# Moving a row scale behind a weight product and four small loads ahead of the large ones, in a two-sided adjacency kernel

## The chip, the core and the metric

The kernel runs on one core of a Trainium2 chip. TensorE (PE; PEld is its weight load), VectorE (DVE), ScalarE (ACT), GpSimd (POOL) and SyncE (SP, which here only issues transfers) run side by side and meet at semaphores. The metric is the device time of one execution in microseconds; lower is better.

## What is computed

```python
h = relu(layernorm(x))                       # x: 5120 x 64, no affine part
u = par_u[0]*par_u[1] * (diag_u[:, None] * h[:2048] @ W_u) + h[:2048]
i = par_i[0]*par_i[1] * (diag_i[:, None] * h[2048:] @ W_i) + h[2048:]
e = concatenate([u, i])                      # 5120 x 64
g = adj @ (adj.T @ e)                        # adj: 5120 x 5120, float32
out = x + layernorm(g) * gamma + beta + h
```

`adj` is 105 MB and is read once. Everything is float32.

## The kernel before

`adj` is cut into 10 panels `p` of 512 columns, and each panel into 10 groups `g` of 512 rows. One transfer of 1 MB brings one group (`natural(p, g)`, L259 to L261). For each panel, `sum_t(p, g)` (L695) adds the group's part of `t = adj.T @ e`: 4 products, which the trace shows as 8 matmuls. When all ten groups are in, `t` is folded and turned: ACT copies one half (`take_odd`, L429), DVE adds the other and transposes (`turn_t`, L587), ACT spreads the result into `t_rep` with 8 copies (`repeat_t`, L435 and L445) and into `t_own` with 4 more. DVE meanwhile transposes groups 0 to 7 in place (`turn`, L574). Then `sum_main(p)` (L735, 256 matmuls) and `sum_rest(p)` (L709, 16 matmuls) add the panel's part of `g`. Groups 8 and 9, called REST, live elsewhere: ACT (`move`, L412) and POOL (L347) first copy them to `rest_kept`, and DVE turns them there (`turn_rest`, L579). In panel 0 the first five of ACT's copies stand ahead of `take_odd(0)` in ACT's order, and they wait until both REST groups have landed.

On PE the order is written out. The prologue makes `e` in five units `u` of 1024 rows. For each unit, before the change: `mean`, `centre` (DVE), `squares` (ACT), `square_sum` (DVE), `root` (ACT), `norm` (DVE: a reciprocal and a multiply of the whole unit), `relu` (ACT), `turn_ego` (PE transposes), `egoT_copy` (ACT), `times_W` (PE), `e_rows` (DVE: the product times the diagonal, plus the relu's rows). `sum_t(0, g)` needs unit `g // 2`. `keep_up(n)` runs n dummy products on an identity matrix. After the prologue come `sum_t(0, 5..9)`, then `sum_t(1, 0..3)`, `sum_main(0)`, `sum_rest(0)`, `sum_t(1, 4..9)`, and from panel 1 on all sums of panel `p + 1` ahead of `sum_rest(p)` and `sum_main(p)`.

SP issues the loads in this order: units 0, 1 and 2 of `x` (`load_x`, 256 KB each), `natural(0, 0)`, the four 16 KB loads of W into a block-diagonal tile (L270), then `natural(0, 1)`, unit 3, `natural(0, 2)`, unit 4, `natural(0, 3)` and on in the order of use. The first 20 groups have room of their own; from then on a load waits for a buffer that PE, ACT and POOL have finished with.

Of the kernel before, what the change touches and what calls it, by code (L numbers as in the profile page):

```python
# [5 lines left out]
def gnn_layer_kernel(nc, x, adj, W_u, diag_u, par_u, W_i, diag_i, par_i, gamma, beta, out):  # L6
# [10 lines left out]
    P = 128  # L17
# [40 lines left out]
    with ctx:  # L58
# [6 lines left out]
        def sem(name):  # L65
            return ctx.enter_context(nc.semaphore(name))
# [41 lines left out]
        rooted = sem("rooted")  # L108
        normed = sem("normed")
        root_warmed = sem("root_warmed")  # L110
# [80 lines left out]
        def ego_rows(u):  # L191
            return EGO[:, u * BANK:(u + 1) * BANK]

        diag_rows = rest_kept[0:GROUPS, 7 * BANK:8 * BANK]

# [57 lines left out]
        def _(sp):  # L253
# [10 lines left out]
            load_x(1)  # L264
            load_x(2)
            natural(0, 0)
            sp.wait_ge(w_zeroed, 1)
            for s, Wm in enumerate((W_u, W_i)):
                for half in range(2):
                    sp.dma_start(w_blk[half * D:(half + 1) * D, s, half * D:(half + 1) * D], Wm[:, :]).then_inc(w_in, 16)  # L270
            natural(0, 1)
            load_x(3)
# [106 lines left out]
        def _(act):  # L379
# [22 lines left out]
            def relu(u):  # L402
                act.wait_ge(normed, u + 1)
                nc.scalar.activation(ego_rows(u), ego_work(u % 2), ACT.Relu).then_inc(ego_ready, 1)

# [29 lines left out]
            def repeat_t(p):  # L435
# [16 lines left out]
                last.then_inc(own_ready, 1)  # L452

            squares(0)
            root(0)
            squares(1)
            relu(0)
            egoT_copy(0)
            root(1)
            squares(2)  # L460
            relu(1)
            take_diag()
            egoT_copy(1)
            root(2)
            squares(3)
            relu(2)
            egoT_copy(2)
            root(3)
            squares(4)
            relu(3)  # L470
            root(4)
            egoT_copy(3)
            relu(4)
            egoT_copy(4)
            move(0)
# [51 lines left out]
        def _(dve):  # L527
# [14 lines left out]
            def centre(u):  # L542
                if u >= 2:
                    dve.wait_ge(ego_ready, u - 1)
                nc.vector.tensor_tensor(rows64(ego_work(u % 2)), unit(x_sb, u), per_row(stats[:, u, 1, :]),
                                        ALU.add).then_inc(centred, 1)
# [5 lines left out]
            def norm(n):  # L552
                dve.wait_ge(rooted, n + 1)
                link(nc.vector.reciprocal(stats[:, n, 4, :], stats[:, n, 3, :]))
                c = rows64(ego_work(n % 2))
                nc.vector.tensor_tensor(c, c, per_row(stats[:, n, 4, :]), ALU.mult).then_inc(normed, 1)

# [5 lines left out]
            def e_rows(u):  # L563
                dve.wait_ge(y_ready, u + 1)
                y = rows64(h_ps[u][:, :])
                scaled = rows64(ego_work(6))
                if u:
                    dve.wait_ge(e_ready, u)
                else:
                    dve.wait_ge(diag_ready, 1)  # L570
                link(nc.vector.tensor_tensor(scaled, y, per_row(diag_sb[:, u * UB:(u + 1) * UB]), ALU.mult))
                nc.vector.tensor_tensor(unit(e_sb, u), rows64(ego_rows(u)), scaled, ALU.add).then_inc(e_ready, 1)
# [22 lines left out]
            centre(0)  # L595
            mean(1)
            square_sum(0)
            centre(1)
            norm(0)
            scale_diag()  # L600
            mean(2)
            square_sum(1)
            centre(2)
            norm(1)
            square_sum(2)
            e_rows(0)
            mean(3)
            centre(3)
            norm(2)
            e_rows(1)  # L610
            mean(4)
            square_sum(3)
            centre(4)
            norm(3)
            e_rows(2)
            square_sum(4)
            norm(4)
            turn(0, 0)
            e_rows(3)
            turn(0, 1)  # L620
# [50 lines left out]
        def _(pe):  # L671
            def turn_ego(u):
                pe.wait_ge(ego_ready, u + 1)
                for j in range(RB):
                    last = nc.tensor.transpose(h_ps[u][:, j * P:(j + 1) * P],
                                               ego_rows(u)[:, j * P:(j + 1) * P], ident[:, :])
                last.then_inc(ego_turned, 1)
# [80 lines left out]

            keep_up(22)
            turn_ego(0)  # L760
            pe.wait_ge(w_in, 16 * 4)
            keep_up(4)
            times_W(0)
            turn_diag()
            keep_up(2)
            turn_ego(1)
            keep_up(3)
            times_W(1)
            keep_up(2)
            sum_t(0, 0)  # L770
            turn_ego(2)
            sum_t(0, 1)
            times_W(2)
            sum_t(0, 2)
            turn_ego(3)
            sum_t(0, 3)
            times_W(3)

# [7 lines left out]

            for g in range(4):
                sum_t(1, g)
            sum_main(0)
            sum_rest(0)  # L790
            for g in range(4, GROUPS):
                sum_t(1, g)
# [50 lines left out]
```

## Time and profile before

| | us |
|---|---|
| median of 3 runs | 386.07 (385.49 to 386.42) |
| time of the profiled execution | 387.03 |
| its span, first to last instruction | 385.2 |
| PE busy in the span | 372.3 (97%) |
| DVE, ACT, POOL busy | 266.6, 175.6, 102.4 |

The profiled execution took 1.8 us more than its span, and 0.96 us more than the median of the runs. All times in rows are microseconds from the start of the span unless marked ns. "Lnnn" is a line of the kernel; an arrow `out<-in` names tiles. What stands in brackets at the end of a row is how long the engine sat idle just before, and what released it. The fp32 products run as several matmuls each, so counts of matmuls are twice those of the code here.

### The profile page before, as it was taken

The page shows a single profiled execution, that of the slowest core. Times are in us where ns is not written, and L with a number is a line of the kernel's source. Part 1 is how long each engine was busy: PE and PEld are TensorE (multiplying, and loading weights), DVE is VectorE, ACT ScalarE, POOL GpSimd, SP SyncE. Part 2 cuts the span into 40 slices and gives each one's busy share as a digit, 9 for nine tenths or more (in the row PEclk, how much of TensorE's full clock was granted, in tenths as well). Part 3 has the DMA queues.
Part 4 walks back from the last instruction along what each step waited for, and adds up shares of the span by engine and source line. Part 5 has one row for each costly group of instructions (what it writes and reads, how often), then busy time and mean ns, then how long its engine had stood idle before and what let it go on. Part 6 is the DMA issues. An engine that isn't in the chain of part 4 may idle for free.

```text
span 385.2 us, 8280 instructions
## 1 busy us (share of the span) xinstructions
PE 372.3 (97%) x3730; PEld 143.9 (37%) x3730; DVE 266.6 (69%) x183; ACT 175.6 (46%) x248; POOL 102.4 (27%) x105
## 2 busy tenths in 40 slices
PE   7999799999999999999999999999999999999992
PEld 7743133333333343333334333332333343334451
DVE  5999858999678837854992787478358927860445
ACT  3532940870843366064508514460644176039232
POOL 1002930732800260053008003400620070044004
PEclk9999999999999999999999999999999999999997
DMA  7999999999389929975993999399669929700004
GB/s 260 380 387 386 386 386 386 387 380 387 139 288 389 386 77 388 388 272 187 382 387 141 339 387 365 110 381 386 220 223 388 386 103 372 277 2 3 3 2 136
DMA packets 56283, 108.16 MB, mean 281 GB/s; under 512 B 2478, under 2 KB 5038, under 8 KB 56248
## 3 DMA queue, kind: packets, MB, share of 16 engines
q1 hardware_dynamic: 55776, 107.42, 76.5%
q8 instruction: 29, 0.48, 0.5%
q10 hardware_dynamic: 472, 0.22, 0.2%
q14 instruction: 6, 0.05, 0.0%
HBM read 106.32 MB, written 1.31 MB: 279 GB/s over the span
## 4 chain that ended last, share of the span: by engine, by line
PE 82%; SPq 8%; DMA 7%; DVE 1%; issue 1%; ACT 0%
PE two_ps L745 36%; PE two_ps L704 35%; PE two_ps L715 9%; DMA sets<-in_adj_dram 7%; SPq L261 7%; PE two_ps L729 1%; SPq L257 1%; SPq L270 1%; DVE x_sb L667 0%; DVE sets L650 0%; DVE sets L638 0%; ACT sets L501 0%; DVE stats L647 0%; DVE stats L643 0%
## 5 line engine op out<-in xcount | busy, mean ns | idle before, releaser
L577 DVE STREAM_TRANSPOSE sets<-sets 128x2048 f32<-128x2048 f32 x80 | 177.8, 2278 | 28.1 <-PE two_ps L704 28.1
L704 PE MATMUL two_ps<-sets,e_sb 128*64 128x512 f32 x656 | 146.9, 595 | 3.2 <-DMA sets<-in_adj_dram 3.2
L348 POOL COPY rest_kept<-rest 32x1024 f32<-32x1024 f32 x72 | 74.6, 1036 | 210.9 <-PE two_ps L715 207.2
L745 PE MATMUL two_ps<-sets,t_rep 32*64 32x512 f32 x2304 | 125.9, 589 | 0.0
L584 DVE STREAM_TRANSPOSE rest_kept<-rest_kept 128x2048 f32<-128x2048 f32 x20 | 45.0, 2288 | 70.5 <-POOL rest_kept L348 50.4
L421 ACT ACTIVATE rest_kept<-rest 32x1024 f32<-32x1024 f32 x72 | 75.9, 1054 | 35.4 <-PE two_ps L715 34.6
L704 PEld LDWEIGHTS two_ps<-sets,e_sb 128*64 128x64 f32 x656 | 45.1, 137 | 98.5 <-issue 85.6
L745 PEld LDWEIGHTS two_ps<-sets,t_rep 32*64 32x64 f32 x2304 | 50.3, 132 | 74.9 <-issue 74.1
L445 ACT ACTIVATE t_rep<-tT_sb 32x512 f32<-32x512 f32 x72 | 45.2, 628 | 42.0 <-PE two_ps L745 39.4
L433 ACT ACTIVATE tT_sb<-two_ps 64x512 f32<-64x512 f32 x10 | 5.9, 594 | 82.8 <-PE two_ps L704 82.8
L715 PE MATMUL two_ps<-rest_kept,t_own 128*64 128x512 f32 x160 | 36.4, 594 | 0.0
L704 PE MATMUL two_ps<-rest,e_sb 128*64 128x512 f32 x144 | 32.4, 592 | 0.0
L715 PEld LDWEIGHTS two_ps<-rest_kept,t_own 128*64 128x64 f32 x160 | 11.2, 137 | 22.9 <-issue 22.8
L704 PEld LDWEIGHTS two_ps<-rest,e_sb 128*64 128x64 f32 x144 | 10.3, 137 | 20.6 <-issue 20.6
L348 POOL COPY rest_kept<-sets 32x1024 f32<-32x1024 f32 x8 | 8.3, 1036 | 34.5 <-DMA sets<-in_adj_dram 34.1
L451 ACT ACTIVATE t_own<-t_rep 32x256 f32<-32x256 f32 x36 | 14.9, 415 | 0.6
L745 PE MATMUL two_ps<-sets 32*64 32x512 f32 x256 | 13.9, 587 | 0.0
L421 ACT ACTIVATE rest_kept<-sets 32x1024 f32<-32x1024 f32 x8 | 8.4, 1054 | 8.5 <-DMA sets<-in_adj_dram 8.4
L757 PE MATMUL two_ps<-ident 128*128 128x128 f32 x66 | 10.1, 313 | 2.0 <-POOL ident L325 1.8
L375 POOL TENSOR_TENSOR x_sb<-x_sb,sets 128x512 f32<-128x512 f32 x4 | 5.0, 1268 | 25.1 <-DVE sets L650 25.1
L757 PEld LDWEIGHTS two_ps<-ident 128*128 128x128 f32 x66 | 9.3, 225 | 2.2 <-POOL ident L325 1.8
L745 PEld LDWEIGHTS two_ps<-sets 32*64 32x64 f32 x256 | 5.7, 132 | 8.0 <-issue 8.0
(52 smaller groups left out, 113.9 us busy)
## 6 DMA issues: line engine op xcount, KB each, us to landing
sets<-in_adj_dram SPq DMA_DIRECT2D x82, 1024.0 KB, 14.1
rest<-in_adj_dram SPq DMA_DIRECT2D x18, 1024.0 KB, 7.6
x_sb<-in_x_dram SPq DMA_DIRECT2D x5, 256.0 KB, 4.5
out_dram<-x_sb SPq DMA_DIRECT2D x9, 128.0 KB, 1.8
out_dram<-x_sb ACTq DMA_DIRECT2D x1, 128.0 KB, 2.0
sets<-in_L_gnn_W_u_dram SPq DMA_DIRECT2D x2, 16.0 KB, 5.3
sets<-in_L_gnn_W_i_dram SPq DMA_DIRECT2D x2, 16.0 KB, 5.0
gamma_sb<-in_L_gnn_ln_gamma_dram ACTq DMA_DIRECT2D x1, 32.0 KB, 5.3
```

The lines of the kernel that those rows point to most:

```text
L261: sp.dma_start(nat_rows(p, g), src.rearrange("(p r) c -> p r c", p=P)).then_inc(landed(p, g), 16)
L348: pool.tensor_copy(dst, src).then_inc(moved_pool, 1)
L421: last = nc.scalar.activation(dst, src, ACT.Copy)
L433: nc.scalar.activation(tT_sb[:, :], tT_ps[p % 2][D:2 * D, :], ACT.Copy).then_inc(odd_taken, 1)
L445: last = nc.scalar.activation(reps(p)[a * Q:(a + 1) * Q, :, dh * Q:(dh + 1) * Q], tT_sb[dh * Q:(dh + 1) * Q, :].rearrange("c (k d) -> c k ...
L451: last = nc.scalar.activation(t_own[part, :, :], reps(p)[part, a * SUB:(a + 1) * SUB, :], ACT.Copy)
L577: nc.vector.transpose(tile, tile).then_inc(turned, 1)
L584: last = nc.vector.transpose(part, part)
L704: last = nc.tensor.matmul(tT_ps[p % 2][half * D:(half + 1) * D, :], e_sb[:, g * RB + r, :], nat_rows(p, g)[:, r, :], start=(g == 0 and r < ...
L715: last = nc.tensor.matmul(h_ps[PAIRS - 1][half * D:(half + 1) * D, :], t_own[:, b, :], tile[:, :, b * Q:(b + 1) * Q], start=(p == 0 and b ...
L745: last = nc.tensor.matmul(h_ps[a][j * D:(j + 1) * D, :], reps(p)[part, q * SUB + b, :], set_rows(p, j)[part, :, column:column + Q], start= ...
L757: nc.tensor.matmul(spare_ps[:, 0:P], ident[:, :], ident[:, :], start=True, stop=True)
```

## The change

- `relu` is now taken of the centred rows before they are scaled, and written to a tile of its own (`clipped_rows`). PE transposes these, and W multiplies them.
- `norm` makes the reciprocal of the root, multiplies it with the scaled diagonal into `row_scale` (128x8), and scales the clipped rows into `ego_rows`, which the sum with `x`, and `e_rows`, still read.
- `e_rows` scales the product by `row_scale` instead of the diagonal.
- The four loads of W are issued after units 0 and 1 of `x` and ahead of unit 2 and of `natural(0, 0)`.
- The order of the prologue on ACT, DVE and PE is another; 22 `keep_up` products stand where 33 stood.
- `sum_t(1, 3)` is done after `sum_rest(0)` instead of ahead of `sum_main(0)`.

```diff
@@ -106,7 +106,8 @@
         squared = sem("squared")
         summed = sem("summed")
         rooted = sem("rooted")
-        normed = sem("normed")
+        clipped = sem("clipped")
+        row_scale = sem("row_scale")
         root_warmed = sem("root_warmed")
         ego_ready = sem("ego_ready")
         ego_turned = sem("ego_turned")
@@ -191,6 +192,10 @@
         def ego_rows(u):
             return EGO[:, u * BANK:(u + 1) * BANK]
 
+        def clipped_rows(u):
+            k = 6 + u % 2
+            return EGO[:, k * BANK:(k + 1) * BANK]
+
         diag_rows = rest_kept[0:GROUPS, 7 * BANK:8 * BANK]
 
         FREE = sets[:, set_slot(LAST - 2, 1), :]
@@ -262,12 +267,12 @@
 
             load_x(0)
             load_x(1)
-            load_x(2)
-            natural(0, 0)
             sp.wait_ge(w_zeroed, 1)
             for s, Wm in enumerate((W_u, W_i)):
                 for half in range(2):
                     sp.dma_start(w_blk[half * D:(half + 1) * D, s, half * D:(half + 1) * D], Wm[:, :]).then_inc(w_in, 16)
+            load_x(2)
+            natural(0, 0)
             natural(0, 1)
             load_x(3)
             natural(0, 2)
@@ -400,8 +405,12 @@
                 nc.scalar.activation(ego_work(4 + u % 2), h_ps[u][:, :], ACT.Copy).then_inc(egoT_ready, 1)
 
             def relu(u):
-                act.wait_ge(normed, u + 1)
-                nc.scalar.activation(ego_rows(u), ego_work(u % 2), ACT.Relu).then_inc(ego_ready, 1)
+
+                act.wait_ge(centred, u + 1)
+                if u >= 2:
+                    act.wait_ge(ego_turned, u - 1)
+                    act.wait_ge(ego_ready, u - 1)
+                nc.scalar.activation(clipped_rows(u), ego_work(u % 2), ACT.Relu).then_inc(clipped, 1)
 
             def take_diag():
                 act.wait_ge(diag_turned, 1)
@@ -451,27 +460,27 @@
                     last = nc.scalar.activation(t_own[part, :, :], reps(p)[part, a * SUB:(a + 1) * SUB, :], ACT.Copy)
                 last.then_inc(own_ready, 1)
 
+            relu(0)
             squares(0)
+            relu(1)
+            egoT_copy(0)
             root(0)
             squares(1)
-            relu(0)
-            egoT_copy(0)
+            take_diag()
+            egoT_copy(1)
+            relu(2)
             root(1)
             squares(2)
-            relu(1)
-            take_diag()
-            egoT_copy(1)
+            egoT_copy(2)
+            relu(3)
             root(2)
             squares(3)
-            relu(2)
-            egoT_copy(2)
+            egoT_copy(3)
+            relu(4)
             root(3)
             squares(4)
-            relu(3)
+            egoT_copy(4)
             root(4)
-            egoT_copy(3)
-            relu(4)
-            egoT_copy(4)
             move(0)
             for p in range(1, LAST):
                 if p > 1:
@@ -541,7 +550,7 @@
 
             def centre(u):
                 if u >= 2:
-                    dve.wait_ge(ego_ready, u - 1)
+                    dve.wait_ge(clipped, u - 1)
                 nc.vector.tensor_tensor(rows64(ego_work(u % 2)), unit(x_sb, u), per_row(stats[:, u, 1, :]),
                                         ALU.add).then_inc(centred, 1)
 
@@ -552,8 +561,13 @@
             def norm(n):
                 dve.wait_ge(rooted, n + 1)
                 link(nc.vector.reciprocal(stats[:, n, 4, :], stats[:, n, 3, :]))
-                c = rows64(ego_work(n % 2))
-                nc.vector.tensor_tensor(c, c, per_row(stats[:, n, 4, :]), ALU.mult).then_inc(normed, 1)
+                if n == 0:
+                    dve.wait_ge(diag_ready, 1)
+                nc.vector.tensor_tensor(stats[:, n, 0, :], stats[:, n, 4, :], diag_sb[:, n * UB:(n + 1) * UB],
+                                        ALU.mult).then_inc(row_scale, 1)
+                dve.wait_ge(clipped, n + 1)
+                nc.vector.tensor_tensor(rows64(ego_rows(n)), rows64(clipped_rows(n)), per_row(stats[:, n, 4, :]),
+                                        ALU.mult).then_inc(ego_ready, 1)
 
             def scale_diag():
                 dve.wait_ge(diag_in, 16 * 4)
@@ -566,9 +580,9 @@
                 scaled = rows64(ego_work(6))
                 if u:
                     dve.wait_ge(e_ready, u)
-                else:
-                    dve.wait_ge(diag_ready, 1)
-                link(nc.vector.tensor_tensor(scaled, y, per_row(diag_sb[:, u * UB:(u + 1) * UB]), ALU.mult))
+                dve.wait_ge(row_scale, u + 1)
+                link(nc.vector.tensor_tensor(scaled, y, per_row(stats[:, u, 0, :]), ALU.mult))
+                dve.wait_ge(ego_ready, u + 1)
                 nc.vector.tensor_tensor(unit(e_sb, u), rows64(ego_rows(u)), scaled, ALU.add).then_inc(e_ready, 1)
 
             def turn(p, g):
@@ -594,29 +608,29 @@
             mean(0)
             centre(0)
             mean(1)
+            centre(1)
+            scale_diag()
             square_sum(0)
-            centre(1)
+            mean(2)
+            centre(2)
+            square_sum(1)
             norm(0)
-            scale_diag()
-            mean(2)
-            square_sum(1)
-            centre(2)
+            e_rows(0)
             norm(1)
+            mean(3)
+            e_rows(1)
             square_sum(2)
-            e_rows(0)
-            mean(3)
             centre(3)
+            mean(4)
             norm(2)
-            e_rows(1)
-            mean(4)
+            e_rows(2)
             square_sum(3)
             centre(4)
             norm(3)
-            e_rows(2)
+            e_rows(3)
+            turn(0, 0)
             square_sum(4)
             norm(4)
-            turn(0, 0)
-            e_rows(3)
             turn(0, 1)
             e_rows(4)
             for g in range(2, SET_GROUPS + 2):
@@ -670,10 +684,10 @@
         @block.tensor
         def _(pe):
             def turn_ego(u):
-                pe.wait_ge(ego_ready, u + 1)
+                pe.wait_ge(clipped, u + 1)
                 for j in range(RB):
                     last = nc.tensor.transpose(h_ps[u][:, j * P:(j + 1) * P],
-                                               ego_rows(u)[:, j * P:(j + 1) * P], ident[:, :])
+                                               clipped_rows(u)[:, j * P:(j + 1) * P], ident[:, :])
                 last.then_inc(ego_turned, 1)
 
             def turn_diag():
@@ -756,25 +770,24 @@
                 for _ in range(count):
                     nc.tensor.matmul(spare_ps[:, 0:P], ident[:, :], ident[:, :], start=True, stop=True)
 
-            keep_up(22)
+            keep_up(10)
             turn_ego(0)
+            keep_up(2)
             pe.wait_ge(w_in, 16 * 4)
+            times_W(0)
+            turn_ego(1)
+            turn_diag()
             keep_up(4)
-            times_W(0)
-            turn_diag()
-            keep_up(2)
-            turn_ego(1)
-            keep_up(3)
             times_W(1)
-            keep_up(2)
+            turn_ego(2)
+            keep_up(6)
             sum_t(0, 0)
-            turn_ego(2)
+            times_W(2)
             sum_t(0, 1)
-            times_W(2)
+            turn_ego(3)
             sum_t(0, 2)
-            turn_ego(3)
+            times_W(3)
             sum_t(0, 3)
-            times_W(3)
 
             pe.wait_ge(diag_ready, 1)
             turn_ego(4)
@@ -784,11 +797,11 @@
             for g in range(2 * (PAIRS - 2), GROUPS):
                 sum_t(0, g)
 
-            for g in range(4):
+            for g in range(3):
                 sum_t(1, g)
             sum_main(0)
             sum_rest(0)
-            for g in range(4, GROUPS):
+            for g in range(3, GROUPS):
                 sum_t(1, g)
             for p in range(1, LAST):
                 for g in t_order(p + 1):
```

## Rows read from the trace of the kernel before

**Rows 1.** The page: the chain that ended last, shares by engine and by line.
```profile
PE 82%; SPq 8%; DMA 7%; DVE 1%; issue 1%; ACT 0%
```
**Rows 2.** The chain that ended last, in order of time, from 32 us: start, duration, what.
```profile
32.49 14.61 DMA sets<-in_adj_dram
47.10 0.04 issue
47.14 1.94 PE two_ps L704 x8
49.08 13.92 PE two_ps L745 x256
```
**Rows 3.** Busy us of each engine by stretch, from the first main sum on.
```profile
core 0: us, PE busy (x) PEld busy (x) DVE busy (x) ACT busy (x) POOL busy (x), PEclk, DMA share, GB/s
49.01:370.00 320.99, 320.28 (x3398) 114.80 (x3396) 216.51 (x111) 145.24 (x197) 83.87 (x82) 1.00 0.76 278
```
**Rows 4.** Timeline of PE, 30 to 50 us: start, duration, line, [idle before].
```profile
30.07 10.29 PE L704 MATMUL two_ps<-sets,e_sb 128*64 128x512 f32 x46
...
41.56 1.94 PE L704 MATMUL two_ps<-sets,e_sb 128*64 128x512 f32 x8 [0.77 <-DMA sets<-in_adj_dram]
44.24 1.94 PE L704 MATMUL two_ps<-sets,e_sb 128*64 128x512 f32 x8 [0.74 <-DMA sets<-in_adj_dram]
47.14 1.94 PE L704 MATMUL two_ps<-sets,e_sb 128*64 128x512 f32 x8 [0.97 <-DMA sets<-in_adj_dram]
49.01 1.54 PE L745 MATMUL two_ps<-sets,t_rep 32*64 32x512 f32 x24
```
**Rows 5.** Timeline of ACT, 36 to 49 us: the chain that makes t_rep.
```profile
36.17 5.32 ACT L421 ACTIVATE rest_kept<-sets 32x1024 f32<-32x1024 f32 x5 [8.35 <-DMA sets<-in_adj_dram]
41.50 0.59 ACT L433 ACTIVATE tT_sb<-two_ps 64x512 f32<-64x512 f32 x1
...
43.59 5.11 ACT L445 ACTIVATE t_rep<-tT_sb 32x512 f32<-32x512 f32 x8 [0.41 <-DVE tT_sb L591]
```
**Rows 6.** Timeline of DVE, 31 to 48 us: the last rows of e, transposes, turn_t(0).
```profile
31.04 0.69 DVE L572 TENSOR_TENSOR e_sb<-sets,rest_kept 128x512 f32<-128x512 f32 x1
31.65 8.89 DVE L577 STREAM_TRANSPOSE sets<-sets 128x2048 f32<-128x2048 f32 x4
42.13 0.68 DVE L589 TENSOR_TENSOR tT_sb<-two_ps,tT_sb 64x512 f32<-64x512 f32 x1 [1.59 <-ACT tT_sb L433]
```
**Rows 7.** Timeline of SP's queue, the first 6 us.
```profile
0.73 1.47 SPq L257 DMA_DIRECT2D x_sb<-in_x_dram  x3
2.24 0.65 SPq L261 DMA_DIRECT2D sets<-in_adj_dram  x1
2.94 1.26 SPq L270 DMA_DIRECT2D sets<-in_L_gnn_W_u_dram  x2
4.24 1.32 SPq L270 DMA_DIRECT2D sets<-in_L_gnn_W_i_dram  x2
5.61 0.61 SPq L261 DMA_DIRECT2D sets<-in_adj_dram  x1
```
**Rows 8.** Stretches as in rows 3: what the DMA engines moved (last column, GB/s).
```profile
2.25:2.50 0.25, 0.25 (x3) 0.25 (x3) 0.00 (x0) 0.18 (x1) 0.00 (x0) 1.00 0.41 135
2.50:2.75 0.25, 0.25 (x3) 0.25 (x2) 0.00 (x0) 0.25 (x1) 0.00 (x0) 1.00 1.02 360
...
2.00:6.00 4.00, 4.00 (x23) 4.00 (x24) 2.15 (x4) 2.08 (x3) 0.12 (x1) 1.00 0.91 302
6.00:10.00 4.00, 3.26 (x28) 2.83 (x26) 3.82 (x10) 1.85 (x5) 0.00 (x0) 1.00 1.04 355
10.00:36.00 26.00, 25.98 (x150) 14.01 (x152) 24.34 (x33) 8.48 (x17) 0.00 (x0) 1.00 1.05 385
```
**Rows 9.** Timeline of PE, 66 to 98 us: sums of panel 1, and the second main sum.
```profile
66.41 7.04 PE L704 MATMUL two_ps<-sets,e_sb 128*64 128x512 f32 x32
73.28 3.60 PE L704 MATMUL two_ps<-rest,e_sb 128*64 128x512 f32 x16
...
97.41 2.83 PE L745 MATMUL two_ps<-sets,t_rep 32*64 32x512 f32 x48
```
**Rows 10.** Small DVE group of the prologue: out<-in, count, busy, mean ns.
```profile
L540 DVE TENSOR_SCALAR stats<-stats 128x8 f32<-128x8 f32 x5 | 0.9, 172 | 0.2
```
**Rows 11.** PE, first sum of the prologue; and DVE at the turn of panel 1.
```profile
15.86 1.94 PE L704 MATMUL two_ps<-sets,e_sb 128*64 128x512 f32 x8
...
77.56 0.68 DVE L589 TENSOR_TENSOR tT_sb<-two_ps,tT_sb 64x512 f32<-64x512 f32 x1 [0.32 <-ACT tT_sb L433]
```
**Rows 12.** Stretches: PE's first microseconds, and the tail after its last product.
```profile
3.00:4.00 1.00, 1.00 (x6) 1.00 (x6) 0.24 (x1) 0.80 (x2) 0.00 (x0) 1.00 1.07 353
6.00:7.00 1.00, 1.00 (x11) 1.00 (x10) 0.96 (x3) 0.11 (x2) 0.00 (x0) 1.00 1.00 348
...
378.30:380.30 2.00, 0.00 (x0) 0.00 (x0) 1.76 (x4) 1.08 (x3) 0.51 (x1) 1.00 0.64 215
380.30:380.80 0.50, 0.00 (x0) 0.00 (x0) 0.47 (x3) 0.00 (x0) 0.27 (x1) 0.78 0.57 191
380.80:381.30 0.50, 0.00 (x0) 0.00 (x0) 0.48 (x1) 0.00 (x0) 0.50 (x1) 0.50 0.00 0
```

## The prediction, made before the changed kernel was run

> **What bounds the kernel now.** I read the page's chain first: PE holds 82% of it, and the rest is mostly the SP queue and DMA [rows 1]. The chain in order of time shows where that rest lies: everything up to 47.14 us is issue and landing of `adj`, and from 47.14 on it is PE almost without a break [rows 2]. Busy time by stretch confirms it: from 49.01 to 370 us PE is busy 320.28 of 320.99 us [rows 3]. The kernel is therefore two pieces in series. Until the first `sum_main` it goes at the pace of memory; after that it goes at the pace of PE, whose work is fixed. Two things decide the end: when `sum_main(0)` can start, and how much PE work is left then.
>
> PE's timeline tells what `sum_main(0)` waits for. Three sums in a row, `sum_t(1, 1..3)`, each wait 0.74 to 0.97 us for their transfer, and start 2.68 and 2.90 us apart, while a sum itself costs far less [rows 4]. The last starts at 47.14, and the main sum follows at 49.01. A second chain ends almost at the same time. ACT idles until both REST groups have landed at 36.17, makes five copies, takes the odd half at 41.50, DVE adds at 42.13 and transposes, and ACT's eight copies into `t_rep` run from 43.59 to 43.59 + 5.11 = 48.70 [rows 5, 6]. It too hangs on a landing, and `sum_main(0)` needs it. So both things ahead of 49.01 are rooted in the stream of `adj`: one in its 14th group, the other in its 10th.
>
> **The scale's move.** It shortens the way to the first rows of `e`: W need no longer wait for square, sum, root and reciprocal. In the profile the first sum of the prologue starts at 15.86 [rows 11], and PE then works through its own backlog until about 40; after that it waits for transfers [rows 4]. An earlier first sum only makes PE wait for landings from an earlier group on. I cost this gain at nothing; its cover is the stream of `adj`. If the cover were gone (all data there), the gain would be the 2 to 3 us by which the first sum can come earlier.
>
> On DVE the new order adds one 128x8 multiply per unit, 5 x 0.17 = 0.9 us by its nearest row [rows 10], and some 0.04 us for each of about ten extra waits, 1.3 us in all. The last unit of `e` moves from 31.04 + 0.69 = 31.7 to at most 33.0. `sum_t(0, 8)` and the REST moves, the first to want it, start at 35.2 or later. DVE's four transposes behind it end at 40.5 + 1.3 = 41.8, still ahead of the odd half at 42.09, for which DVE waits 1.59 us now [rows 6]. Behind nothing: 0, at most +0.3 us if the landings did not move. `relu` and `egoT_copy` are the same ACT instructions in another order, beside 8.35 us of idle time [rows 5]: 0. The wait of the first `norm` for the diagonal stands ahead of DVE's `e_rows(0)` and later work; it can only delay rows of `e` that memory covers.
>
> **W's transfers ahead.** This is the term that lies on the path. SP issues in order, and an issue costs about 0.65 us for W: from 2.94 to 5.61 is 2.67 us for the four [rows 7]. Before, these 2.67 us were hidden, since three units of `x` and `natural(0, 0)`, 1.8 MB, were already queued, and the DMA engines drained them meanwhile. After, only 0.5 MB of `x` is queued when W's issues begin at 1.7 us. Unit 2 is issued at 4.40 and `natural(0, 0)` at 4.90 instead of 1.74 and 2.24; `natural(0, 1)`, at 5.61, and all behind it are not moved.
>
> How much the stream loses: from issue at 0.73 the first full rate stands at 2.50 [rows 7, 8], so bytes flow about 1.6 us after an issue starts. Unit 2 flows from 4.40 + 1.6 = 6.0. Until 6.0 the kernel before has moved 4.0 us x 302 GB/s = 1.21 MB [rows 8]; the changed one can have moved two units and W, 0.52 + 0.07 = 0.59 MB. The 0.62 MB missing cost 0.62 / 0.385 = 1.6 us at the later rate [rows 8]. Some comes back: between 6 and 10 us the stream ran at 355 and not 385 GB/s, when W's short rows were in it, 0.12 MB or 0.3 us. The loss, D, is 1.3 to 1.6; I take 1.5, nearer the upper because the 355 need not be W's doing. The lower end is 0 (no gain: the bytes can't come before they are asked for), the upper is all of SP's delay, 2.67. The stream is full from 10 to 47 us at 385 GB/s, so D can't be made up on the way, and every landing comes D later.
>
> A sentence by itself on the notes: the Trainium skill, page "DMA: Bandwidth & Descriptors", section "Latency and other measured facts", gives about 0.6 us to the first byte for queues like SP's; counted from the end of an issue that would have unit 2 flow at about 5.5 rather than 6.0, and D would be about 1.0 and the forecast 388.6. This trace shows the longer way, 1.6 us from the start of the issue to the full rate, and the sum above goes by that.
>
> **The group that moves.** `sum_t(1, 3)` no longer stands ahead of `sum_main(0)`. A sum costs (73.28 - 66.41) / 4 = 1.72 us of PE [rows 9]. The main sum could now start when `sum_t(1, 2)` is done, 44.24 + 1.94 + D = 46.18 + D [rows 4]. But `t_rep` is ready at 48.70 + D, because that chain begins at REST's landing and nothing in it is shortened [rows 5, 6]. So PE waits 2.52 us, and starts at about 48.78 + D instead of 49.01: 0.23 gained, and 1.72 more work behind it. Net +1.5 us. In other words, before the change the fourth group filled a hole that the chain of `t_rep` leaves in PE anyway. What gets later behind it: DVE's transposes of panel 1 have one more behind `sum_rest(0)`, 2.2 us, with `turn_t(1)` at about 79.4 + D instead of 77.56 [rows 11]; `sum_main(1)`, the first to need it, starts at 97.41 [rows 9]. No cost.
>
> **Sum.** D + 1.5 = 3.0 us. On the profiled execution: 385.2 + 3.0 = 388.2 span, 390.0 reported. That execution lies 0.96 above the median of the runs, so against the median the changed kernel takes 386.07 + 3.0 = 389.1 us.
>
> **Rivals.** (B) *The hole costs the clock.* PE's granted clock is 1.00 through holes of up to 0.97 us [rows 4, 3]. In the tail, where no product runs from 378.3 on, it is full until 380.3, 0.78 on average to 380.8, then 0.50 [rows 12]: it falls after some 2.3 us of rest. The hole ahead of `sum_main(0)` is 2.5 us, about as long. At the start PE did 6 matmuls in a microsecond at 3 us and 11 at 6 us [rows 12]; that slower stretch lasts from 1.8 to about 5, and cost half of 3.2 us. With 1.6 us on top the time is 390.7. For it: the lengths are that close. Against: PE does 1.7 us of work in each 2.7 us just before, and the tail is one sample. The skill's page "TensorE: Matmul & The Clock Gate", section "HAM oscillation", has the same mechanism: a wait for data between bursts of products lets the clock fall, and the next burst starts slow.
>
> (C) *W costs the stream next to nothing.* If x's two units and W keep the engines busy until unit 2 flows, D is 0 to 0.7 and the time 387.6 to 388.3; I write 387.9. Against it stand the 0.59 MB, which last 1.5 us at full rate and not 3.5.
>
> (D) *Not slower.* The hole ahead of `sum_main(0)` closes, because `t_rep` comes earlier than its chain of today: if the main sum starts right behind `sum_t(1, 2)`, at 46.18 + D, the result is D - 2.83 + 1.72 = D - 1.1, 386.5 at D = 1.5, and faster once D is under 1.1. It would need ACT to begin REST's copies before REST's landing, or to take the odd half ahead of the five copies, 5.3 us; in the diff neither order is touched. It decides from a chain 2.5 us shorter on. Also in it is that the loss of the stream is covered by something that I don't see.
>
> (E) *The change doesn't do what it says*: W lands no earlier, since it queues behind `x`, and the first sum stays near 15.9. The end is still set by D and the moved group, so this changes the prologue and not the time.
>
> **Chances and range.** Forecast 0.62, B 0.2, C 0.1, D 0.08, E inside the forecast. 8 in 10 must hold the forecast with its D from about 0.7 to 2.67 (388.3 to 390.2), most of B (up to 391), and part of C: 387.7 to 391.2. A difference of 0.2%, 0.77 us, is about what a measurement of this kernel can tell from no change. Faster by more has 0.04 (D with a small D term), within it 0.05, slower 0.91.
>
> **What would show it.** `natural(0, 0)` issued near 4.9; low DMA throughput between 4 and 6 us; REST landing (ACT's first copy of L421) at 37.7 instead of 36.17; L445 ending at 50.2; PE idle about 2.5 us ahead of the first L745, which starts at 50.3; then no more idle time than now, and 1.72 us more work. B would show as a granted clock of 0.5 in the first microseconds after the hole. The prediction is wrong if REST lands no later, or if the first L745 starts less than a microsecond behind `sum_t(1, 2)`.

## The result, and the profile after

The changed kernel is slower: 1.0101 times the kernel before, 95% interval 1.0082 to 1.012. Measured beside each other in 16 executions each, the medians are 391.31 us (388.96 to 393.15) and 386.76 us (385.49 to 389.92). The ratio is +3.9 us (+3.2 to +4.6); on the 386.07 us of the three runs that the prediction started from it gives 390.0 us. The forecast was 389.1 with a range of 387.7 to 391.2: direction and range hold, and the likeliest value is 0.9 us low.

The page of the changed kernel, its busy time and its chain by engine, the counterpart of [rows 1]:

```profile
PE 372.6 (96%) x3708; PEld 144.0 (37%) x3708; DVE 266.9 (68%) x188; ACT 174.7 (45%) x248; POOL 102.4 (26%) x105
...
PE 77%; DMA 11%; SPq 7%; ACT 3%; DVE 1%; issue 1%; ACTq 0%
```

PE's busy time is nearly the same (372.6 us against 372.3): 11 dummy products fewer, and one slower stretch, told below. The profiled execution (391.63 us, span 389.8) is 4.6 us longer in span. ACT has entered the chain with 3%. The chain in order of time (start, duration, what) shows where:

```profile
23.38 14.22 DMA sets<-in_adj_dram
37.67 1.06 ACT rest_kept L430
...
49.58 0.64 ACT t_rep L454
50.35 15.69 PE two_ps L759 x256
66.04 3.58 PE two_ps L729 x16
69.62 29.18 PE two_ps L718 x136
```

Before, the chain went from a landing straight to a sum [rows 2]. Now it goes from REST's landing at 37.67 through ACT's copies and the making of `t_rep`, and only then to the main sum. The timelines of PE, ACT and DVE give the same with idle times (compare [rows 4], [rows 5], [rows 6]):

```profile
45.77 1.94 PE L718 MATMUL two_ps<-sets,e_sb 128*64 128x512 f32 x8 [0.77 <-DMA sets<-in_adj_dram]
50.35 15.69 PE L759 MATMUL two_ps<-sets,t_rep 32*64 32x512 f32 x256 [2.63 <-ACT t_rep L454]
...
37.67 5.33 ACT L430 ACTIVATE rest_kept<-sets 32x1024 f32<-32x1024 f32 x5 [9.28 <-DMA sets<-in_adj_dram]
45.09 5.11 ACT L454 ACTIVATE t_rep<-tT_sb 32x512 f32<-32x512 f32 x8 [0.41 <-DVE tT_sb L605]
...
32.87 8.88 DVE L591 STREAM_TRANSPOSE sets<-sets 128x2048 f32<-128x2048 f32 x4
43.63 0.68 DVE L603 TENSOR_TENSOR tT_sb<-two_ps,tT_sb 64x512 f32<-64x512 f32 x1 [1.88 <-ACT tT_sb L442]
```

REST lands 37.67 - 36.17 = 1.50 us later, `t_rep` is ready at 45.09 + 5.11 = 50.2, and PE stands idle 2.63 us ahead of the main sum. This idle stretch is called the hole below. The main sum's 256 matmuls then take 15.69 us instead of 13.92. Busy time by stretch says why: the last three columns are the granted clock, the DMA share and GB/s.

```profile
50.35:51.00 0.65, 0.65 (x16) 0.43 (x24) 0.00 (x0) 0.64 (x2) 0.65 (x1) 1.00 1.04 381
51.00:52.00 1.00, 1.00 (x26) 0.33 (x15) 0.00 (x0) 0.95 (x4) 1.00 (x2) 0.71 1.05 385
52.00:53.00 1.00, 1.00 (x24) 0.53 (x16) 0.00 (x0) 1.00 (x1) 0.74 (x1) 0.50 1.06 389
54.00:55.00 1.00, 1.00 (x16) 0.38 (x8) 0.90 (x1) 0.07 (x1) 0.00 (x0) 0.59 1.06 385
```

The clock is still at 1.00 when PE resumes; it falls to half (from 2.4 GHz to 1.2) at about 51.4, a microsecond into the main sum, and is back at about 54.8. This is called the fall below. The start of the stream, the counterpart of [rows 7] and [rows 8]:

```profile
1.75 1.20 SPq L273 DMA_DIRECT2D sets<-in_L_gnn_W_u_dram  x2
2.98 1.24 SPq L273 DMA_DIRECT2D sets<-in_L_gnn_W_i_dram  x2
4.26 0.59 SPq L262 DMA_DIRECT2D x_sb<-in_x_dram  x1
4.89 1.28 SPq L266 DMA_DIRECT2D sets<-in_adj_dram  x2
...
4.00:6.00 2.00, 2.00 (x12) 2.00 (x11) 1.90 (x5) 0.73 (x2) 0.00 (x0) 1.00 0.39 58
```

Between 4 and 6 us the DMA engines move 58 GB/s; in the kernel before they moved 310 in that stretch. The account of the profiled execution: the main sum starts 50.35 - 49.08 = 1.27 us later, 1.72 us of `sum_t(1, 3)` are left behind it, and the main sum takes 1.77 us more. That adds up to 4.8 us; the span grew by 4.6.

### The profile page after: what moved, and what is told of

Its sections match the earlier page's. It is cut to its first block, busy times and chain, and to the rows that moved or that the text cites. A ratio compares the mean times of both kernels' runs of the same rounds, so it can differ in the third digit from the quotient of the medians.

```text
span 389.8 us, 8250 instructions
## 1 busy us (share of the span) xinstructions
PE 372.6 (96%) x3708; PEld 144.0 (37%) x3708; DVE 266.9 (68%) x188; ACT 174.7 (45%) x248; POOL 102.4 (26%) x105
## 4 chain that ended last, share of the span: by engine, by line
PE 77%; DMA 11%; SPq 7%; ACT 3%; DVE 1%; issue 1%; ACTq 0%
PE two_ps L759 36%; PE two_ps L718 31%; DMA sets<-in_adj_dram 11%; PE two_ps L729 9%; SPq L266 5%; ACT rest_kept L430 1%; ACT t_rep L454 1%; PE two_ps L743 1%; SPq L262 1%; SPq L273 1%; DVE x_sb L681 0%; DVE sets L664 0%; DVE sets L652 0%; DVE tT_sb L605 0%; DVE tT_sb L603 0%
## 5 line engine op out<-in xcount | busy, mean ns | idle before, releaser
L759 PE MATMUL two_ps<-sets,t_rep 32*64 32x512 f32 x2304 | 127.6, 595 | 2.6 <-ACT t_rep L454 2.6
L759 PEld LDWEIGHTS two_ps<-sets,t_rep 32*64 32x64 f32 x2304 | 52.0, 133 | 77.6 <-issue 72.5
L771 PE MATMUL two_ps<-ident 128*128 128x128 f32 x44 | 7.9, 347 | 1.8 <-POOL ident L330 1.8
L365 POOL TENSOR_TENSOR x_sb<-x_sb,beta_sb 128x512 f32<-128x512 f32 x5 | 6.2, 1280 | 10.3 <-DMA beta_sb<-in_L_gnn_ln_beta_dram 10.3
```

The lines of the kernel that those rows point to most:

```text
L365: pool.tensor_tensor(unit(x_sb, u), unit(x_sb, u), per_column(beta_sb[:, :]), ALU.add).then_inc(res_ready, 1)
L759: last = nc.tensor.matmul(h_ps[a][j * D:(j + 1) * D, :], reps(p)[part, q * SUB + b, :], set_rows(p, j)[part, :, column:column + Q], start= ...
L771: nc.tensor.matmul(spare_ps[:, 0:P], ident[:, :], ident[:, :], start=True, stop=True)
```

## The experiments

Theory: three terms, 1.5 us for the later stream, 1.5 for the moved group (the 1.72 us of it less 0.23), and a fall of the clock behind the hole that is worth 1.8 us when it happens. Rivals: the new prologue costs something by itself; the moved group is free; W's bytes, not SP's time, cost the stream. All ratios below are to the kernel before, run on the same chip; a microsecond is 0.26%.

**Filling the hole** (changed kernel, dummy products added).

```diff
                 sum_t(1, g)
+            keep_up(12)
             sum_main(0)
```

> The changed kernel with 12 dummy products (about 2.4 us of PE) between sum_t(1, 2) and sum_main(0). Theory: the 3.9 us that the changed kernel lost are 1.5 for the later stream, 1.5 for the moved group and, on average, 0.9 to 1.2 for a fall of the granted clock behind the hole. With the hole filled the clock stays at 1.00 through the first main sum, which takes 13.9 us and not 15.7, and the time is 3.0 us above the kernel before (about 389.7). Rival: the clock falls for another reason (the thinner PE work of the new prologue); then it falls here too, and the time stays about 3.9 above.

Measured: ratio 1.0079 (1.0051 to 1.0107), +3.0 us, median 390.05. PE's timeline:

```profile
47.60 2.94 PE L771 MATMUL two_ps<-ident 128*128 128x128 f32 x24
50.48 13.99 PE L759 MATMUL two_ps<-sets,t_rep 32*64 32x512 f32 x256
```

The main sum starts as late as in the changed kernel, behind products that compute nothing, and takes 13.99 us instead of 15.69. The mean granted clock was 0.994 to 0.998 in all seven executions; in the 16 of the changed kernel it was 0.992 or less in ten. So the fall belongs to the hole. The mean clock alone is a weak sign of it: it was 0.992 or less in 4 of the 18 executions of the kernel before run beside this one, too. The two medians differ by 1.3 us, the two ratios by 0.9, with intervals that overlap: the trace shows the 1.7 us of one fall, and its mean share is less well known.

**Putting the group back** (changed kernel, one count).

```diff
-            for g in range(3):
+            for g in range(4):
                 sum_t(1, g)
             sum_main(0)
...
-            for g in range(3, GROUPS):
+            for g in range(4, GROUPS):
```

> The changed kernel with sum_t(1, 3) ahead of sum_main(0) again. Theory: the fourth group fills the hole for nothing, the main sum starts at about 50.5, no hole over 1 us is left, the clock holds, and only the stream's 1.5 us remain: 1.5 above the kernel before. Rival (the moved group is free, since PE waits anyway): no change against the changed kernel, 3.9 above.

Measured: 1.0034 (1.0011 to 1.0058), +1.3 us, median 387.64. PE's timeline:

```profile
48.13 1.94 PE L718 MATMUL two_ps<-sets,e_sb 128*64 128x512 f32 x8 [0.78 <-DMA sets<-in_adj_dram]
50.00 13.99 PE L759 MATMUL two_ps<-sets,t_rep 32*64 32x512 f32 x256
```

The main sum starts at 50.00, no later than with the group moved, and 1.72 us of work are already done. REST landed 0.36 us earlier in this execution, at 37.31; counted from REST's landing the main sum starts after 12.69 us here and after 12.68 in the changed kernel. The group had filled the hole for nothing. What is left is the stream's term.

**W's transfers ahead, alone** (kernel before, SP's order).

```diff
             load_x(1)
-            load_x(2)
-            natural(0, 0)
             sp.wait_ge(w_zeroed, 1)
             ... the four loads of W ...
+            load_x(2)
+            natural(0, 0)
```

> The kernel before with only the four loads of W issued ahead of unit 2 of x and natural(0, 0). Theory: the stream has little queued between about 4 and 6 us, REST lands at 37.7, t_rep and the main sum come 1.5 us later: 1.5 above the kernel before. Rival (C of the prediction): 0 to 0.7 above.

Measured: 1.0048 (1.0026 to 1.0069), +1.9 us, median 388.38. ACT's first REST copy, and the stream between 4 and 6 us:

```profile
38.60 5.32 ACT L421 ACTIVATE rest_kept<-sets 32x1024 f32<-32x1024 f32 x5 [10.14 <-DMA sets<-in_adj_dram]
...
4.00:6.00 2.00, 2.00 (x13) 2.00 (x12) 1.86 (x6) 0.63 (x1) 0.00 (x0) 1.00 0.21 32
```

The first sum came at 15.22 instead of 15.86, and nothing was gained by it. REST landed at 38.60 in this execution, at 37.67, 37.63 and 37.31 in the three others with this order on SP. With SP's order of before, and ACT's copies released by the landing, it was 35.99 to 37.03 in six executions. The means are 37.80 and 36.44, so the term is about 1.4 us, and that the pair in the profiles before and after shows 1.50 is in part luck. Against the kernel with the group put back, this one differs by the move of the scale and the order that goes with it: +1.3 us there and +1.9 here, with intervals that overlap. So with W early that move costs nothing that the runs can tell.

**The group moved, alone** (kernel before, the count 4 made 3 in both loops).

> The kernel before with only sum_t(1, 3) moved behind sum_rest(0). Theory: PE idles 2.5 us until t_rep at 48.7, then has 1.72 us more work: 1.5 above the kernel before when the clock holds, and up to 1.8 more when it falls in the hole (the prologue is the old one, so a fall here is the hole's). Rival: the fall comes from the new prologue; then exactly 1.5 above and a granted clock of 1.00.

Measured: 1.0074 (1.0047 to 1.0101), +2.9 us, median 389.6. PE's timeline, and busy time by stretch:

```profile
44.05 1.94 PE L704 MATMUL two_ps<-sets,e_sb 128*64 128x512 f32 x8 [0.73 <-DMA sets<-in_adj_dram]
48.66 15.69 PE L745 MATMUL two_ps<-sets,t_rep 32*64 32x512 f32 x256 [2.67 <-ACT t_rep L445]
...
49.00:51.00 2.00, 2.00 (x32) 0.94 (x24) 0.00 (x0) 1.95 (x4) 2.00 (x2) 0.55 1.05 387
```

The old prologue, the same hole, the same fall (at about 49.2, 0.6 us into the main sum), the same 15.69 us. The mean clock was 0.986 to 0.991 in five of six executions. The sixth, at 0.997, took 390.07 us all the same, so something besides the clock scatters these times by a microsecond or two. A part of it shows in the kept profiles: from the end of the first main sum to PE's last product they take 313.9 to 315.2 us (less 1.72 where the group is moved), at a full clock, and the two longest, before and after, hold a wait of 0.69 and 0.71 us for a landing of `adj`. What scatters the landings is open. The two parts alone, +1.9 and +2.9, add up to 4.8 us where both together cost 3.9; with their intervals that is no contradiction and no proof.

**The move of the scale without W ahead.** Two kernels: the changed one with W's loads in their old place, and the same with the group back as well.

> The changed kernel with the loads of W issued behind unit 2 of x and natural(0, 0), as before. Theory: REST lands at 36.2 again instead of 37.7, t_rep is ready at 48.7, the hole stays, so 1.5 us less than the changed kernel: 1.5 above the kernel before without a fall of the clock and up to 3.3 with one. Rival (W early is what feeds the first rows of e, and they decide): slower than the changed kernel.

> The move of the scale and the new order of the prologue alone: W's loads in their old place, and sum_t(1, 3) ahead of sum_main(0). Theory: covered by the stream, 0 against the kernel before, within 0.3 us, main sum at 49.0. Rival (the new prologue, with 1.3 us more of DVE work, has a price of its own): 1 us or more above.

Measured: 1.0148 (1.0106 to 1.0191), +5.7 us, and 1.0138 (1.0096 to 1.0179), +5.3 us. My theory failed in both: I had 1.5 to 3.3 and 0. The rival of the second, that the new prologue has a price of its own, was right by far. That the first is only 0.4 us above the second says little, since both intervals are 1.6 us wide to either side. The timelines of PE and DVE in the second:

```profile
11.35 2.07 PE L704 MATMUL two_ps<-sets,rest_kept 128*128 128x128 f32 x8 [3.35 <-DMA sets<-in_L_gnn_W_i_dram]
52.48 15.46 PE L759 MATMUL two_ps<-sets,t_rep 32*64 32x512 f32 x256 [3.08 <-ACT t_rep L454]
...
15.24 0.17 DVE L566 TENSOR_TENSOR stats<-stats,diag_sb 128x8 f32<-128x8 f32 x1 [5.04 <-ACT diag_sb L417]
36.39 0.69 DVE L586 TENSOR_TENSOR e_sb<-sets,rest_kept 128x512 f32<-128x512 f32 x1
37.00 8.88 DVE L591 STREAM_TRANSPOSE sets<-sets 128x2048 f32<-128x2048 f32 x4
45.80 0.65 DVE L603 TENSOR_TENSOR tT_sb<-two_ps,tT_sb 64x512 f32<-64x512 f32 x1
```

PE waits 3.35 us for W, and behind that wait in PE's order stand the diagonal's transposes. ACT takes the diagonal only then, and the first `row_scale` on DVE waits 5.04 us for it. The last unit of `e` is done at 37.1 instead of 31.7, REST has landed before that, and `turn_t(0)` runs straight behind DVE's transposes with no idle time. DVE's cover ahead of `turn_t(0)` is the 1.59 us of [rows 6], and the prediction had spent 1.3 of it on DVE's extra work; a wait of 5.04 us was in no sum. The main sum starts 3.5 us later than before and, with a fall of the clock, takes 15.46 us.

Two more kernels take this apart. The first adds 18 dummy products ahead of the wait for W:

```diff
-            keep_up(2)
+            keep_up(20)
             pe.wait_ge(w_in, 16 * 4)
```

> The move of the scale alone (W's loads and sum_t(1, 3) as before), with 18 more dummy products ahead of the wait for W, so that PE isn't idle there. Theory: what makes that kernel 5 us slower is a chain of waits from W's late landing over the diagonal's transposes (queued on PE behind that wait) to DVE, which idles 5 us; the clock is a small part. So the granted clock stays at 1.00 through the prologue, and 1 to 1.5 us come back: about 4 above the kernel before. Rival: the low clock is the cause, and 0 to 1 above is left.

Measured: 1.0046 (1.0017 to 1.0074), +1.8 us. Stretch 10 to 36 us, without and with the extra products, and DVE in the second:

```profile
10.00:36.00 26.00, 24.66 (x137) 14.12 (x139) 19.17 (x36) 6.82 (x15) 0.00 (x0) 0.93 1.05 385
```

```profile
10.00:36.00 26.00, 26.00 (x161) 15.06 (x161) 19.95 (x36) 6.81 (x15) 0.00 (x0) 1.00 1.05 386
...
14.34 0.17 DVE L566 TENSOR_TENSOR stats<-stats,diag_sb 128x8 f32<-128x8 f32 x1 [4.23 <-ACT diag_sb L417]
44.92 0.65 DVE L603 TENSOR_TENSOR tT_sb<-two_ps,tT_sb 64x512 f32<-64x512 f32 x1
...
51.59 4.98 PE L759 MATMUL two_ps<-sets,t_rep 32*64 32x512 f32 x88 [1.80 <-ACT t_rep L454]
```

(The last row is PE's; its view ended there, and the whole main sum takes 13.99 us.) 3.5 us came back where I expected 1 to 1.5. The clock held in the prologue, DVE's chain ended 0.9 us earlier, the hole ahead of the main sum shrank from 3.08 to 1.80 us, and no fall followed it. I had put about 4 of the 5.3 us on the chain of waits, and 1.8 are left: about half of that share was clock.

The second does the diagonal's and unit 1's transposes ahead of the wait:

```diff
-            keep_up(2)
+            turn_diag()
+            turn_ego(1)
             pe.wait_ge(w_in, 16 * 4)
             times_W(0)
-            turn_ego(1)
-            turn_diag()
+            keep_up(2)
```

> The move of the scale alone, with PE doing the transposes of the diagonal and of unit 1 ahead of the wait for W. Theory: DVE's 5 us of idle time ahead of row_scale shrink to what W itself leaves it waiting for (e_rows(0), about 3 us), the last rows of e come about 1.5 to 2 us earlier than 37.1, and the time is about 3 us above the kernel before. Rival (W alone decides, whatever stands behind it): no change, 5 above.

Measured: 1.0013 (0.999 to 1.0036), +0.5 us where I expected about 3. DVE and PE (the view of PE ended at 56; the whole main sum takes 13.99 us):

```profile
43.88 0.65 DVE L603 TENSOR_TENSOR tT_sb<-two_ps,tT_sb 64x512 f32<-64x512 f32 x1
...
50.55 5.84 PE L759 MATMUL two_ps<-sets,t_rep 32*64 32x512 f32 x104 [0.78 <-ACT t_rep L454]
```

DVE's long wait is gone: ahead of the first `e_rows` it waits 1.06 us and not the 3 that I expected. `turn_t(0)` runs 1.9 us earlier than in the kernel it is compared with, the hole ahead of the main sum is 0.78 us, and the main sum sees no fall. The prologue does see one here (PE's clock is 0.50 from 12 to 14 us), so a full clock in the prologue isn't needed for the gain. The order of two items behind one wait was worth 4.8 us, more than the whole change; the two profiles show 1.9 of it as an earlier start of the main sum and 1.5 as the fall that did not come.

**W's loads on ACT's queue**, in the changed kernel with the group back, and in the kernel before: the four loads are taken out of SP's code and stand first in ACT's.

> The changed kernel with sum_t(1, 3) ahead of sum_main(0) again, and W's four loads issued by ACT as its first work instead of by SP between x and adj. Theory: what costs the 1.5 us is SP's time, in which nothing large is queued, and not W's bytes; with SP free the stream is full from 2.5 us on, REST lands at 36.2 or a little earlier, and W still lands by about 6. ACT's first work of the prologue starts 0.9 us later, and DVE's slack ahead of turn_t(0) covers most of it: the time is 1 us below the same kernel with W on SP, 0 to 0.5 above the kernel before. Rival: W's short rows cost the stream wherever they are issued; then no change.

Measured: 1.0063 (1.0037 to 1.0089), +2.4 us; expected 0 to 0.5. ACT's REST copies, its queue, and DVE:

```profile
36.51 5.33 ACT L430 ACTIVATE rest_kept<-sets 32x1024 f32<-32x1024 f32 x5 [5.24 <-DMA sets<-in_adj_dram]
...
5.69 1.28 ACT L390 ACT_TABLE_LOAD   x1 [5.69 <-issue]
...
10.46 0.15 DVE L574 TENSOR_TENSOR par_product<-par_sb 10x1 f32<-10x1 f32 x1 [3.56 <-DMA par_sb<-in_L_gnn_par_i_dram]
```

The part on the stream was right: with SP free, the DMA engines move 278 GB/s between 4 and 6 us and REST lands at 36.51, so the 1.5 us are SP's time and not W's bytes. The part on ACT was not: its table load moves from 2.3 to 5.7, its first useful work from 5.3 to 7.1, and the tiny loads of `par`, issued behind W, land so late that DVE waits 3.56 us for them. Nor did W land by 6: the last of its loads, issued at 3.0, took 5.6 us.

> The kernel before with W's four loads issued by ACT as its first work, nothing else. Theory: no cost in the stream, which starts on natural(0, 1) 2.7 us earlier; REST lands at 35.9 to 36.2; W lands by 6 and never holds PE up. The time is that of the kernel before or up to 0.5 us less, and executions with W late are gone. Rival: ACT's late start (0.9 us) passes through to the main sum: 0.5 to 1 above.

Measured: 0.9996 (0.9973 to 1.0019), no difference. Its profiled execution took 391.71 us, far above the median of 387.12, and isn't read here.

**A shorter chain to `t_rep`** (kernel before, group moved).

```diff
-                        if p == 0 and s == ACT_MOVES[1] and a == 0:
+                        if p == 0 and s == ACT_MOVES[0] and a == 2:
                             take_odd(0)
-                        elif p == 0 and s == ACT_MOVES[1] and a == 1:
+                        elif p == 0 and s == ACT_MOVES[1] and a == 0:
                             repeat_t(0)
...
-            for g in range(2, SET_GROUPS + 2):
+            for g in range(2, SET_GROUPS + 1):
                 turn(0, g)
             turn_t(0)
-            for g in range(SET_GROUPS + 2, 2 * SET_GROUPS):
+            for g in range(SET_GROUPS + 1, 2 * SET_GROUPS):
```

> The kernel before with sum_t(1, 3) moved and the chain to t_rep shortened: ACT takes the odd half behind its third REST copy instead of its fifth and spreads t behind the fifth, DVE turns three groups instead of four ahead of turn_t(0). Theory: t_rep is ready at about 46.4 instead of 48.7, right behind sum_t(1, 2) at 46.2, the main sum starts at 46.5, 2.5 earlier, with 1.72 more work behind it: 0.8 us below the kernel before. Rival (the main sum then waits for a transposed group or the rest rows instead): no gain.

Measured: 1.0032 (1.0 to 1.0065), +1.2 us where I expected -0.8. PE in the profiled execution:

```profile
11.27 1.65 PE L757 MATMUL two_ps<-ident 128*128 128x128 f32 x8 [1.77 <-DMA sets<-in_L_gnn_W_i_dram]
...
50.27 16.87 PE L745 MATMUL two_ps<-sets,t_rep 32*64 32x512 f32 x256 [3.58 <-DVE sets L577]
```

The main sum is released by a transpose of DVE (L577), not by `t_rep`: DVE now has three groups left behind `turn_t(0)` where it had two, as the rival said. But this execution (391.74 us) was one of three in which the clock was 0.984 or less, with W landing at 11.27 and a low clock in the prologue too. The other nine took 386.4 to 388.0, and no profile of one of them was taken. That DVE binds there as well is likely and not shown.

**Guarding the old prologue against a late W** (kernel before).

```diff
+            turn_diag()
+            keep_up(8)
             pe.wait_ge(w_in, 16 * 4)
-            keep_up(4)
             times_W(0)
-            turn_diag()
```

> The kernel before with PE doing the diagonal's transposes and eight dummy products between unit 0's transposes and the wait for W, and no dummy products behind that wait. Theory: executions of the kernel before in which W lands late (its landing took 4.5 to 6.7 us in the profiles so far) lose time in the same way as the move of the scale alone, by an idle PE at a low clock and work queued behind the wait; this takes both away and costs nothing else. Median 0 to 0.5 us below the kernel before, and fewer executions over 388. Rival: the scatter has nothing to do with W; then the same median and the same scatter.

Measured: 1.0001 (0.9966 to 1.0036). The mean clock was never under 0.994 in 12 executions, against 0.992 or less in 3 of 17 of the kernel before beside it, but two of the 12 took over 389 us at a full clock. The low clocks may have gone; the median and most of the scatter have not. No kernel here beats the one before.

## Why the prediction was right, and where it was off

- *What bounds the kernel*: right. The main sum's start and the work behind it account for the whole difference; the prologue's earlier first sum (14.08 instead of 15.86) brought nothing, and PE waits for landings from `sum_t(0, 7)` on instead (32.23 us).
- *DVE's extra work*: forecast at most 1.3 us, covered. The four transposes start at 32.87 instead of 31.65, 1.22 us later, and DVE still waits 1.88 us ahead of `turn_t(0)`, since REST is later too.
- *The stream's term*: forecast 1.5 us. REST's landing moved by 1.50 us (1.4 on average over the profiles); the time by 1.3 us with the group back and by 1.9 in the old kernel. Two parts of its sum were off and cancelled: by 6.0 us the changed kernel had moved 0.68 MB and not 0.59, which is 0.2 us less loss, and the 0.3 us that were to come back between 6 and 10 us did not, for the stream ran at 340 GB/s there against 355 before. The mechanism is shown by the throughput of 58 GB/s between 4 and 6 us, and by its absence with W on another queue. The first-byte figure of the Trainium skill ("DMA: Bandwidth & Descriptors", "Latency and other measured facts"), shorter than this case's row, would have put the term at about 1.0; the measured landing sides with the row.
- *The moved group*: forecast 1.5 us, from a hole of 2.52. The hole was 2.63 us. With no fall in either, the kernel whose hole is filled with dummies costs 3.0 us and the one with the group back 1.3: the difference is 1.7 us.
- *The clock*: rival B, 1.6 us at a chance of 0.2. One fall costs 15.69 - 13.92 = 1.77 us (1.70 against the 13.99 of the timelines), and it came in about ten of 16 executions, judged by their mean clock; where in the execution the clock was low is known only for the profiled ones. This is the step that made the forecast 0.9 us low: the term was sized rightly and its chance was not. The reason I gave against it, that PE works 1.7 us of each 2.7 just before, did not prevent it. But the form was not the one forecast: the first microsecond behind the hole still ran at 1.00. The mechanism in the Trainium skill that I cited beside it ("TensorE: Matmul & The Clock Gate", "HAM oscillation") has the next burst start slow: the trace agrees on the wait and the slow stretch behind it, and not on where the slow stretch begins, at 51.4 and not at 50.35.
- *The scale's move at nothing*: right for this change and for an incomplete reason. I named the stream as cover and the wait of the first `norm` for the diagonal as harmless. The cover on DVE is the 1.6 us that I had read and nearly spent, and the wait was harmless because W had landed: alone, the move costs 5.3 us. I should have followed what is queued on PE behind the wait for W, since DVE waits for it through ACT. The two parts of the change are one: the new order needs W early.
- *Rival E* (W lands no earlier) is excluded: W lands 2.1 to 2.7 us after its issue instead of 4.9 to 5.4. *Rival C* (W costs the stream 0 to 0.7 us) too: W's order alone costs 1.9 us, 1.0 at the least by its interval. *Rival D* too: it would have needed the chain to `t_rep` to be shorter, and it was 12.5 us from REST's landing to its end, before and after.

## What to carry to other kernels

Where a stream of loads is the bound, the issuing queue's time is free only while enough bytes are already queued; before you put small loads ahead, sum what is in flight against the issues' duration. An idle engine ahead of a bound stage is a slot: work taken out of it costs its full length later, and on PE the hole may cost the clock besides, so fill it with real work. And when an operation is moved, list what is queued behind every wait it depends on: the same change cost nothing with W early, 5.3 us with W late, and 0.5 with two items put ahead of the wait.

## What the runs showed that was not expected

- The granted clock fell after PE had resumed, a microsecond into the main sum, and stayed at half for about 3.4 us of dense work. In the profiled executions it fell at the hole ahead of that sum where the hole was 2.63, 2.67, 3.08, 3.58 or 5.23 us long, and not where it was 1.99 or shorter. In the three with the longest holes it fell 0.2 to 1.0 us before PE resumed; in the other two 1.1 and 0.6 us after.
- Four loads of 16 KB behind 1.8 MB of others landed 4.5 to 6.4 us after their issue; behind 0.5 MB, in 1.9 to 2.8 us.
- REST's landing, 11 MB into a stream that reads 385 to 387 GB/s from 10 us on, scatters by 1.0 us with the old order and by 1.3 us with the new one, so a term of 1.5 us is not the same in any two executions.
